# Three weight splits brought into the last attention pass, and selecting rows of 16x8 read with a stride of zero

## The edit

- The splits of the shared expert, expert 0 and, newly, expert 1 run in step 7, during the last attention pass: ScalarE makes a high part behind the exponentials of units 10, 14 and 22, and waits before the first of them for the three loads (sgu, sdn, wgu; 16 counts each); GpSimd makes the low parts in the same step.
- Expert 1's parts lie in the query tile `Qm`, which for that is allocated outside of the attention.
- The load of the down weights gets a semaphore of its own, for which the second down product waits.
- The moe block starts without the split of expert 1 on ScalarE and GpSimd.
- The rows that pick an expert's weight were a tile of 16x8x128, written by GpSimd; now 16x8 are written, and the matmul reads a column 128 times with a stride of zero.

```diff
-PR_AT, ..., ROUTE_AT, WEIGHTS_AT = 4, 5, 6, 12, 16, 31, 29, 38, 6
+PR_AT, ..., ROUTE_AT = 4, 5, 6, 12, 16, 31, 29, 38
+WEIGHTS_AT = (10, 14, 22)
...
-                        sp.dma_start(env["wdn"], wdn.rearrange("e (a f) c -> f e a c", a=FC)).then_inc(raw_in, 16)
+                        sp.dma_start(env["wdn"], wdn.rearrange("e (a f) c -> f e a c", a=FC)).then_inc(wdn_in, 16)
...
-                    if step == STEPS[-1]:
+                    if step == STEPS[-2]:
                         for n, (raw, high, low) in enumerate(env["first_splits"]):
                             pool.wait_ge(w_first, n + 1)
                             nc.gpsimd.tensor_tensor(rounded(low), raw, high, ALU.subtract).then_inc(w_first_low, 1)
...
-                        if s == WEIGHTS_AT and step == STEPS[-1]:
-
-                            act.wait_ge(raw_in, 64)
-                            act.wait_ge(m_ready, PASSES)
-                            for raw, high, _ in env["first_splits"]:
-                                nc.scalar.activation(rounded(high), raw, ACT.Copy).then_inc(w_first, 1)
+                        if s in WEIGHTS_AT and step == STEPS[-2]:
+
+                            if s == WEIGHTS_AT[0]:
+                                act.wait_ge(raw_in, 48)
+                                act.wait_ge(m_ready, PASSES)
+                            raw, high, _ = env["first_splits"][WEIGHTS_AT.index(s)]
+                            nc.scalar.activation(rounded(high), raw, ACT.Copy).then_inc(w_first, 1)
...
-        combT, chosen = sb("combT", [2 * E, TOK]), sb("chosen_rows", [2 * E, E, P])
+        combT, chosen = sb("combT", [2 * E, TOK]), sb("row_of", [2 * E, E])
...
-                    if 0 < e < E:
-                        pe.wait_ge(w_low, e)
+                    if 1 < e < E:
+                        pe.wait_ge(w_low, e - 1)
...
-                    nc.tensor.matmul(weight_ps[:, 0:TOK], rounded(chosen[:, e, :]), rounded(combT[:]),
+                    nc.tensor.matmul(weight_ps[:, 0:TOK], rounded(chosen[:, e:e + 1].to_broadcast([2 * E, P])), rounded(combT[:]),
                                      start=True, stop=True).then_inc(weight_mm, 1)
...
+                    if k == 1:
+                        pe.wait_ge(env["wdn_in"], 16)
...
-                high_part(1)
                 gated(0)
...
-                    pool.wait_ge(w_high, n)
+                    pool.wait_ge(w_high, n - 1)
...
-                nc.gpsimd.tensor_tensor(rounded(chosen[:]), bc(ident[0:2 * E, 0:E], P), bc(ident[0:2 * E, E:2 * E], P), ALU.add)\
+                nc.gpsimd.tensor_tensor(rounded(chosen[:]), ident[0:2 * E, 0:E], ident[0:2 * E, E:2 * E], ALU.add)\
                   .then_inc(rows_ok, 1)
-                low_part(1)
                 low_part(2)
...
+        queries = env["Qm"][:].rearrange("p b n -> p (b n)")
+        second_hi, second_lo = queries[:, 0:2 * F], queries[:, 2 * F:4 * F]
+        env["first_splits"] = ((env["sgu_raw"], sgu_hi, sgu_lo), (env["wgu_raw"][:, 0, :], first_hi, first_lo),
+                               (env["wgu_raw"][:, 1, :], second_hi, second_lo))
```

More of the change, by code:

```diff
@@ L96 @@
 SECOND_LATER, SOONER = 16, 38
-PR_AT, O_AT, RWD_AT, LN_AT, LNQ_AT, GATE_EXP_AT, GATE_AT, ROUTE_AT, WEIGHTS_AT = 4, 5, 6, 12, 16, 31, 29, 38, 6
+PR_AT, O_AT, RWD_AT, LN_AT, LNQ_AT, GATE_EXP_AT, GATE_AT, ROUTE_AT = 4, 5, 6, 12, 16, 31, 29, 38
+WEIGHTS_AT = (10, 14, 22)
 OTHERS = (
@@ L323, in pipeline @@
         Kp, Qp, V = sb("Kp", [P, 2, PAIRS, NK], BF16), sb("Qp", [P, 2, MPAD], BF16), sb("V", [P, 2, KT, H, HD + 1])
-        k_r, Qm = env["k_r"], sb("Qm", [D, 2, MPAD])
+        k_r, Qm = env["k_r"], env["Qm"]
         probs = sb("probs", [P, NP_, QW])
@@ L368, in pipeline @@
         rx_ok, xh_ok, xl_ok, rnm_ok = (sem(n) for n in ("rx_ok", "xh_ok", "xl_ok", "rnm_ok"))
-        space_free, raw_in = sem("space_free"), env["raw_in"]
+        space_free, raw_in, wdn_in = sem("space_free"), sem("raw_in"), env["wdn_in"]
         w_first, w_first_low = sem("w_first"), sem("w_first_low")
@@ L1104, in mixture_of_experts @@
         sb = lambda name, shape, dt=F32: st.enter_context(nc.sbuf_tensor(name, shape, dt))
-        wgu_hi, wgu_lo = sb("wgu_hi", [D, E - 1, 2 * F]), sb("wgu_lo", [D, E - 1, 2 * F])
-        combT, chosen = sb("combT", [2 * E, TOK]), sb("chosen_rows", [2 * E, E, P])
+        wgu_hi, wgu_lo = sb("wgu_hi", [D, E - 2, 2 * F]), sb("wgu_lo", [D, E - 2, 2 * F])
+        combT, chosen = sb("combT", [2 * E, TOK]), sb("row_of", [2 * E, E])
         xc, xc_hi, xc_lo = sb("xc", [D, 2, TOK]), sb("xc_hi", [D, 2, TOK]), sb("xc_lo", [D, 2, TOK])
@@ L1117, in mixture_of_experts @@
             sem(n) for n in ("gate_mm", "up_mm", "clip_ok", "silu_ok", "hidden_ok", "down_mm", "yT_ok", "y_back", "x_ok", "out_done"))
-        SPLITS = [*env["first_splits"][1:]] + [(wgu_raw[:, e, :], wgu_hi[:, e - 1, :], wgu_lo[:, e - 1, :]) for e in range(1, E)]
+        SPLITS = [*env["first_splits"][1:]] + [(wgu_raw[:, e, :], wgu_hi[:, e - 2, :], wgu_lo[:, e - 2, :]) for e in range(2, E)]
         with nc.Block() as block:
@@ L1313, in build @@
         sem = lambda name: st.enter_context(nc.semaphore(name))
-        env = {"sem": sem, "raw_in": sem("raw_in")}
+        env = {"sem": sem, "wdn_in": sem("wdn_in")}
         for name, shape in (("x_sb", [NQ, B * D]), ("ident", [P, P]), ("tg", [P, 2 * LAYERS]),
@@ L1317, in build @@
                             ("desc_f", [NQ, FE]), ("desc_r", [NQ, E]), ("causal", [NQ, NQ]),
-                            ("xg", [D, TOK]), ("xT_hi", [D, TOK]), ("xT_lo", [D, TOK]), ("comb", [NQ, B, 2 * E]), ("k_r", [D, 2, NK])):
+                            ("xg", [D, TOK]), ("xT_hi", [D, TOK]), ("xT_lo", [D, TOK]), ("comb", [NQ, B, 2 * E]), ("k_r", [D, 2, NK]),
+                            ("Qm", [D, 2, MPAD])):
             env[name] = sb(name, shape)
@@ L1349, in build @@
         sgu_hi, sgu_lo, first_hi, first_lo = (keys[:, int(a):int(b)] for a, b in zip(ends, ends[1:]))
-        env["first_splits"] = ((env["sgu_raw"], sgu_hi, sgu_lo), (env["wgu_raw"][:, 0, :], first_hi, first_lo))
+        queries = env["Qm"][:].rearrange("p b n -> p (b n)")
+        second_hi, second_lo = queries[:, 0:2 * F], queries[:, 2 * F:4 * F]
+        env["first_splits"] = ((env["sgu_raw"], sgu_hi, sgu_lo), (env["wgu_raw"][:, 0, :], first_hi, first_lo),
+                               (env["wgu_raw"][:, 1, :], second_hi, second_lo))
         env["f0_w"] = expert_space[:, 0:sizes["wqk"] + sizes["wve"] + sizes["woe"]]
```

## The computation

```
x = x + tanh(g_xattn[0]) * attention_0(layernorm(x), ctx)
x = x + tanh(g_ffn[0])   * expert_attention(layernorm(x))      # 16 gated experts
x = x + tanh(g_xattn[1]) * attention_1(layernorm(x), ctx)
x = x + tanh(g_ffn[1])   * moe(x)
# moe: xn = layernorm(x) * gamma + beta; p = softmax(xn @ router_w)   (8 experts)
#      comb = the two largest p of a token, divided by their sum, at their experts; else 0
#      swiglu(xn, gu, dn): gate, up = split(xn @ gu); clip gate to +-10; (silu(gate) * up) @ dn
#      moe = sum over e of comb[:, e] * swiglu(xn, gate_up[e], down[e]) + swiglu(xn, shared)
```

## The kernel as it stood

| what | us |
|---|---|
| time, median of 3 runs (lowest, highest) | 552.18 (551.05, 557.54) |
| the profiled execution: its time, and the span of its slowest core (7) | 553.39, 551.6 |
| spans of the eight cores | 539.6 to 551.6 |
| TensorE busy; VectorE; ScalarE; GpSimd | 447.6; 353.6; 303.6; 153.1 |
| last attention pass: first exponential, copy of its result out of PSUM | 431.52, 460.02 |
| moe block: first instruction of TensorE | 471.81 |
| TensorE idle from the last heads to the routing: busy of 464 to 472 | 2.15 of 8.00 |
| granted TensorE clock at 458 to 464; 464 to 491; 491 to 550 | 1.00; 0.50; 0.99 |
| other VectorE operations there: an add of 100x128, a scaling of 100x8 | 0.29, 0.23 |

### One profiled run, no edit

The page is one execution under the profiler, slowest core; times in us unless marked ns, Lnnn a source line. Parts: engine busy times, 40 slices in busy tenths (PEclk is TensorE's granted clock), DMA queues, the critical chain, the costliest instruction groups (busy, mean ns, idle before and its releaser), DMA issues. The chain is left out here.

```text
span 551.6 us, 13874 instructions; the slowest of 8 cores (539.6 to 551.6 us)
## 1 busy us (share of the span) xinstructions
PE 447.6 (81%) x5222; PEld 331.0 (60%) x5222; DVE 353.6 (64%) x980; ACT 303.6 (55%) x692; POOL 153.1 (28%) x127
## 2 busy tenths in 40 slices
PE   2594488898799889979798879888995884599996
PEld 1352356575586667757576658666674552477774
DVE  3898386676955687368838783847762325766663
ACT  0352375684656576448645765647784684344331
POOL 1717170142403422150407050602000002344410
PEclk9997597897999998999899989979997898569999
DMA  9849759149028602680149004910393940000000
GB/s 173 220 99 123 120 71 110 55 82 120 11 96 99 70 2 93 79 92 4 68 72 117 10 12 117 116 22 3 101 125 51 339 126 1 1 1 1 1 0 17
DMA packets 25129, 41.63 MB, mean 75 GB/s; under 512 B 11807, under 2 KB 12863, under 8 KB 24935
## 3 DMA queue, kind: packets, MB, share of 16 engines
q1 hardware_dynamic: 25063, 40.73, 43.6%
HBM read 30.82 MB, written 9.77 MB: 74 GB/s over the span
## 5 line engine op out<-in xcount | busy, mean ns | idle before, releaser
L630 ACT ACTIVATE probs<-scores 128x400 f32<-128x400 f32 (+1 forms) x384 | 177.4, 506 | 107.6 <-PE scores L1035 106.6
L955 PE MATMUL slot<-k_r,Qm 128*128 128x480 f32 (+1 forms) x312 | 142.9, 495 | 9.6 <-DVE k_r L699 4.7
L1035 PE MATMUL scores<-Qp,Kp 99*128 99x200 bf16 (+1 forms) x768 | 126.3, 264 | 10.4 <-DMA Qp<-mscr 7.1
L715 DVE TENSOR_REDUCE mx<-slot 128x1 f32<-128x484 f32 x104 | 68.4, 658 | 79.8 <-PE slot L955 79.4
L1049 PE MATMUL o_ps<-probs,V 128*9 128x100 f32 (+1 forms) x3072 | 92.5, 263 | 17.2 <-issue 17.2
L1035 PEld LDWEIGHTS scores<-Qp,Kp 99*128 99x128 bf16 (+1 forms) x768 | 61.9, 106 | 57.5 <-issue 30.5
L1049 PEld LDWEIGHTS o_ps<-probs,V 128*9 128x9 f32 (+1 forms) x3072 | 66.0, 94 | 37.8 <-issue 27.2
L955 PEld LDWEIGHTS slot<-k_r,Qm 128*128 128x128 f32 x312 | 63.1, 209 | 21.9 <-DVE mx L719 8.5
L610 ACT ACTIVATE over<-slot 128x480 f32<-128x480 f32 x104 | 60.0, 577 | 21.4 <-PE slot L955 21.3
L719 DVE CUSTOM_DVE_ANT_0 over<-slot,over 128x480 f32<-128x480 f32 x104 | 67.8, 652 | 5.2 <-PE slot L955 5.0
L505 POOL TENSOR_TENSOR key_space<-key_space 128x480 f32<-128x480 f32 (+1 forms) x24 | 27.0, 1126 | 125.4 <-DVE key_space L703 125.4
(11 more groups left out here) (217 smaller groups left out, 641.6 us busy)
## 6 DMA issues: line engine op xcount, KB each, us to landing
Kp<-kscr SPq DMA_DIRECT2D x48, 361.0 KB
kscr<-key_space SPq DMA_DIRECT2D x8, 1083.0 KB, 5.5
expert_space<-in_f_wgu SPq DMA_DIRECT2D x1, 4096.0 KB, 16.4
ctx<-in_ctxT SPq DMA_DIRECT2D x4, 541.5 KB, 18.2
expert_space<-in_f_w SPq DMA_DIRECT2D x1, 2048.0 KB, 21.8
Qp<-qscr SPq DMA_DIRECT2D x96, 12.5 KB
qscr<-qs SPq DMA_DIRECT2D x8, 75.0 KB, 2.6
rows<-in_rows SPq DMA_DIRECT2D x1, 266.0 KB, 9.6
```

Of the source, the lines that this page charges most:

```text
L630: nc.scalar.activation(probs[0:w, n % NP_], scores[0:w, n % NE, 0:QW], ACT.Exp).then_inc(exped, 1)
L715: now_read(nc.vector.tensor_reduce(mx[:, 0, i:i + 1], src[:, 0:CUT[1]], AX.X, ALU.max), step, kind, n)
L955: last = nc.tensor.matmul(slot[:, 0:CUT[part + 1] - CUT[part]], rounded(Qm[:, j % 2, cols(i // NTH, P)]), rounded(k_r[:, j % 2, CUT[part]: ...
L1035: last = nc.tensor.matmul(scores[0:KW[n], unit % NE, cols(a, 2 * NQ)], Kp[0:ROWS + SH, nb, g, KS[n]:KS[n] + KW[n]], Qp[0:ROWS + SH, nb, co ...
```

## On the chip

Run time went down by 1.4%.

The changed kernel takes 545.59 us (median; 544.8 to 546.9) against 554.86 us of the kernel before beside it: a ratio of 0.986, with a 95% interval of 0.9823 to 0.9897. The ratio is taken from fast runs alone, and one run of the kernel before, of 566.13 us, was in a slower state of the chip and counts in its median only. The gain is 1.4%, or 7.8 us (0.014 x 554.86), where 3 us were forecast.

What follows compares the result with a forecast made beforehand. The prediction took a chain of small VectorE steps to bound the kernel where the change acts, and TensorE with ScalarE in the last attention pass. 552.2 - 5.5 + 2.5 gave about 549.0 us, range 545.0 to 552.5.

Steps and rivals of the forecast that it cites:

- 5.5 us won around the routing: Last heads and last batch's routing: two VectorE operations no longer last as long as GpSimd beside them; gain 5.5 us.
- 2.5 us lost in the last attention pass: Last attention pass: ScalarE's wait for the weight load lengthens it by 1.5 us and its copies by 1 us.
- the add to the heads: VectorE's bias add to the heads, 2.33 us beside expert 0's low part on GpSimd, was to give back 2.0 us.
- the scaling: First scaling of the last batch's routing on VectorE, 4.03 us beside GpSimd, was to give back 3.8 us.
- 3.8 us of stall: Last batch's routing: time VectorE's first scaling gives back once low parts move to the pass and selecting rows shrink.
- 0.3 us: Routing: part of the 3.8 us lost again because TensorE's first gate products then end last.
- The block's term: Start of the moe block: 3.8 us given back by the routing's first scaling, of which some 0.3 us is lost again.
- the cost of the pass: Last attention pass: 2.5 us in all, from ScalarE's wait for the large weight load and its copies.
- a wait of ScalarE of 1.9 us: After unit 10 of the last pass, ScalarE waits for the load landing at 441.7 us; 1.5 us lengthens the pass.
- its three copies: ScalarE's copies in the last pass, one of 0.4 us and two of 1.05 us; 1 us lengthens the pass.
- its strongest way to the other side: Last pass: the load wait idles TensorE until its clock falls to 0.5; cost becomes 7 us, time 554 us.

## Review

### Why the prediction was right in direction and too small

The forecast was 549.0 us, 5.5 us won around the routing and 2.5 us lost in the last attention pass, a gain of 3.0 us; the measured gain is 7.8 us (ratio 0.986, from 0.9823 to 0.9897). Cut into stages, 3.7 us of the difference lie in the block of the mixture of experts (moe), 1.0 us in the pass and 0.2 us between the two.

**The main cause** is the end of a stall on VectorE that had cost TensorE twice. In the kernel before, the first scaling of the last batch's routing took 4.03 us beside two GpSimd operations, the selecting rows and expert 1's low part; it now takes 0.23 us. The routing weights of the experts are ready 4.1 us sooner, and TensorE's wait for them shrinks from 3.58 to 0.31 us on the slowest core. With that wait gone the granted clock of TensorE returns to 1.00 (2.4 GHz) 3.0 to 4.5 us into the moe block and stays there, where before each core spent 17.1 to 27.3 us at 0.50 around the start of the block (now 10.2). This takes another 3.1 us off the block, whose median falls from 78.33 to 71.13 us. Both are shown: 16 useless matmuls during the wait, with the stall left as it was, made the kernel before 0.6% faster (ratio 0.9938, 0.9913 to 0.9964), and a delay of 3.9 us put ahead of the routing in the changed kernel lengthened the block by 6.1 us and left a ratio of 0.9976 (0.9937 to 1.0015). With the useless matmuls the part of the block behind the routing took 66.4 to 66.5 us on every core, as in the changed kernel, although no split had been moved; in the kernel before it took 68.1 to 70.9 us.

**Right: what held VectorE.** The prediction read from the matching ends that the add to the heads (2.33 us) and the scaling (4.03 us) last as long as GpSimd works beside them. With the large rows alone put back into the changed kernel, the scaling took 1.70 us and ended 0.03 us behind their writing; with the small rows alone put into the kernel before, a later scaling took 2.40 us and ended 0.03 us behind the low part. The add now takes 0.29 us, and the stretch from the pass to the block is 2.2 us shorter, where 2.0 were forecast. The Trainium skill, "SBUF — State Buffer", Who interferes with whom, says that a VectorE operation in a two-port mode, or one with two inputs in SBUF against a GpSimd operation that reads SBUF, waits for the whole of a GpSimd operation that started first. The add, which has two inputs in SBUF, agrees with 2.33 us, and so do the scalings of 1.70 and 2.40 us, whose mode the traces do not name. The stall of 4.03 us goes further: it lasted through the rows and through the low part as well, which began 1.64 us behind the scaling's start.

**Wrong: the step that failed is the price of the routing's delay.** The prediction counted 3.8 us of stall, took off 0.3 us because TensorE's own products would then end last, and stopped there. The profile before shows TensorE's clock at 0.50 from 464 to 491 us, and the prediction did not ask what held it there. The 0.3 us were not lost: on all eight cores of the changed kernel the four transposes that the routing releases on TensorE start within 0.07 us of VectorE's last step. The clock rose during TensorE's first products, so that on six cores the transposes took 0.51 us instead of 0.83. So the weights came 4.1 us sooner, not 3.5, and behind the routing the clock gave back 3.1 us that stood in no term of the sum. The block's term should have been 7.2 us, not 3.5.

**Too high for most cores: the cost of the pass.** The forecast was 1.5 us for a wait of ScalarE of 1.9 us on the load of the expert weights and 1 us for its three copies; the median pass grew by 1.5 us in all, and by 1.1 us against the 24 profiled cores of kernels that have no copies in the pass (27.1 us). On five of eight cores ScalarE met no wait, because the load had landed, and on two others waits of about 1 us left no mark. Where the wait was 2.89 us, the pass grew to 30.9 us and TensorE's clock fell to 0.50 again, which is what the prediction named as its strongest way to the other side: it happened, on one core of the eight. A long pass is not the mark of the wait alone, though: in the kernel before, without a copy in the pass, two cores took 28.5 us, with the clock at 0.50 for 3.4 us late in it, and the other six 26.3 to 26.9. With the copies put behind units 16, 20 and 26, instead of 10, 14 and 22, no core waited and the time stayed the same, 545.71 us.

### What to carry to other kernels

When a small operation of VectorE lasts until a GpSimd operation beside it ends, count its length and then look at what TensorE does meanwhile: if it waits at a low clock, the work behind the wait pays as well. A stall of the same kind is still in the changed kernel and costs nothing that shows: a product of 128x400 on VectorE takes 2.07 us beside expert 2's low part (0.57 without), and TensorE has no wait for it. Before taking a stall out, the clock's part of its price can be measured by giving TensorE something to do in the wait. Work that only has to be done ahead of a block can be put into an earlier stretch where the other engines have slack, as the three copies here, which cost about 1 us in the pass; its inputs should have landed by then.

### What the runs showed of the hardware

Useless work made a kernel faster: 3.58 us of matmuls whose results are never read brought 3.4 us. A short wait went with a loss of clock: with the large rows alone put back into the changed kernel TensorE waited 1.26 us early in the block on the slowest core, and the cores spent 13.7 to 20.5 us at 0.50, against 10.2 us on all eight where the wait was 0.31 us on the slowest core. The wait is not all that decides: with the copies later in the pass one core of eight spent 13.7 us at 0.50 without a wait that shows. Matmuls with weights read at a stride of zero started and ran as those with written-out rows did: 0.45 us at the full clock in either form.
